# A four-layer block on eight cores: expert weights of layer 1 spread by DMA as fp32 rows, borders between stages without branches, and a reordered front

### Which function is being tuned?

```python
def _L1_ffn_ref(hidden_states, router_w, expert_bias, w_gate, w_down, w_gate_shared, w_down_shared):
    NUM_EXPERTS, TOP_K, ROUTED_SCALE, HIDDEN, INTER = 160, 8, 2.5, 128, 64
    x = hidden_states.reshape(-1, H)
    probs = jax.nn.sigmoid(x @ router_w.T + expert_bias[None, :])
    top_w, top_idx = jax.lax.top_k(probs, TOP_K)
    top_w = top_w / (jnp.sum(top_w, axis=-1, keepdims=True) + 1e-09) * ROUTED_SCALE
    combine = jnp.zeros((T, NUM_EXPERTS)).at[jnp.arange(T)[:, None], top_idx].set(top_w)
    h1 = jax.nn.silu(jnp.einsum('th,eih->eti', x, w_gate))
    h1w = h1 * combine.T[:, :, None]
    routed = jnp.einsum('eti,ehi->th', h1w, w_down)
    return (routed + jax.nn.silu(x @ w_gate_shared.T) @ w_down_shared.T).reshape(B, S, H)
```

### What was edited?

Layer 1: the router's weights stay fp32. TensorE turns them in four pieces inside `linear_attention`, ScalarE copies them into rows, SP stores them to a table in DRAM, and for each group of eight experts (four blocks) two transfers read four rows each and write them to 64 partitions each: 1 MB into one of four slots in SBUF. VectorE multiplies from the slot. The bf16 split on VectorE, the 0/1 matrix and the four bf16 products per group are gone. The first 54 of the 81 expert blocks are loaded in `mamba_scan`, in place of the first 27 in `linear_attention`.

```diff
 class WideRouter:
-        step(dve.tensor_tensor(weight[:, :, :], weight[:, :, :], per_token(recip), ALU.mult))
-        yield
-        dve.wait_ge(self.parts_zero, 1)
-        step(dve.tensor_copy(part[0], by_row(weight)))
-        step(dve.tensor_tensor(by_row(rest), by_row(weight), part[0], ALU.subtract))
-        yield
-        step(dve.tensor_copy(part[1], by_row(rest)))
-        dve.tensor_tensor(part[2], by_row(rest), part[1], ALU.subtract).then_inc(self.parts_ready, 1)
-        dve.wait_ge(self.parts_ready, 1)
+        dve.tensor_tensor(weight[:, :, :], weight[:, :, :], per_token(recip), ALU.mult).then_inc(self.weight_ready, 1)
+        dve.wait_ge(self.weight_ready, 1)
+    def sync_store(self, sp, c):
+        sp.wait_ge(self.rows_ready, 2 * (c + 1))
+        for rows, (begin, end) in zip(self.rows, self.heads):
+            dst = bass.AP(self.table.tensor, (c * self.E + begin // 2) * CH,
+                          [[CH, (end - begin) // 2], [self.E // 2 * CH, 2], [1, CH]])
+            sp.dma_start(dst, rows[:, c * CH:(c + 1) * CH]).then_inc(self.stored[c], 16)
 class WideExperts:
-    EARLY = 3 * PART
+    EARLY = 6 * PART
+    SLOTS = 4
+    def sync_spread(self, sp, n):
+        c, quad = divmod(n, self.QUADS)
+        if quad == 0:
+            self.router.wait_stored(sp, c)
+        half = P // 2
+        for a in range(2):
+            row = c * self.router.E + a * self.WEIGHTED + quad * self.QUAD
+            src = bass.AP(self.router.table.tensor, row * CH, [[0, half], [1, self.QUAD * CH]])
+            sp.dma_start(self.slot(n)[a * half:(a + 1) * half, :, :].rearrange("p i t -> p (i t)"), src
+                         ).then_inc(self.slot_in[n % self.SLOTS], 16)
 linear_attention:
+                router.sync_store(sp, 0)
+                experts.sync_spread(sp, 0)
+                router.sync_store(sp, 1)
 finish_linear:
+                for n in range(1, experts.SLOTS):
+                    experts.sync_spread(sp, n)
                 experts.load_parts(sp, late, experts.EARLY, NB)
                 prefetch(sp)
+                for n in range(experts.SLOTS, NC * experts.QUADS):
+                    c, quad = divmod(n - experts.SLOTS, experts.QUADS)
+                    sp.wait_ge(hid_ready, c * NB + (quad + 1) * QUAD)
+                    experts.sync_spread(sp, n)
-                router.tensor_turn(pe, pw)
                 for k in range(N):
-                    if r < experts.WEIGHTED and r % QUAD == 1:
-                        spread(k)
                     if k >= LAG:
                         down(k - LAG)
-                router.scalar_rows(act, pw, comb)
-                        dve.wait_ge(spread_mm, c * (experts.WEIGHTED // QUAD) + r // QUAD + 1)
-                        dve.tensor_tensor(hid[:, k % BUF, :], pw[:, r % QUAD, :], sg[:, k % BUF, :],
+                        n = c * experts.QUADS + r // QUAD
+                        if r % QUAD == 0:
+                            experts.wait_slot(dve, n)
+                        dve.tensor_tensor(hid[:, k % BUF, :], experts.slot(n)[:, r % QUAD, :], sg[:, k % BUF, :],
                                           ALU.mult).then_inc(hid_ready, 1)
```

```diff
+    def border(self):
+        self.borders += 1
+        arrived = self.nc.alloc_semaphore(f"arrived{self.borders}")
+        self.nc.clear_and_free_semaphores([*self.ended, *self.passed])
+        for eng in (self.nc.sync, self.nc.tensor, self.nc.scalar, self.nc.vector, self.nc.gpsimd):
+            eng.drain().then_inc(arrived, 1)
+            wait_apart(eng, arrived, self.ENGINES)
+        self.ended, self.passed, self.last = [], self.last, [arrived]
-        with nc.Block() as block:
+        with nc.engines() as block:
```

```diff
-                product(0)
-                product(1)
...
-                    product(2 + h)
+                    product(2 * h)
+                    product(2 * h + 1)
...
-                for k in range(BEFORE + 1, AMONG):
-                    product(k)
-                    next(turns, None)
+                for _ in turns:
+                    pass
+                angles.vector_end(dve)
...
-                angles.vector_end(dve)
```

```diff
-                    router.spread(sp)
+                    router.spread(sp, 0, CH, 0)
+                    for hh in range(GH):
+                        sp.wait_ge(mrow_in[hh], 32)
                     stacks.load(sp, 3)
+                    router.spread(sp, CH, CH, 1)
```

More of the change, by code:

```diff
@@ L43, with __init__, sync, tensor @@
 CLOCK_STEPS, CLOCK_TAIL, CLOCK_SCAN, CLOCK_FIRST = 8, 16, 16, 24
+class Core:
+    ENGINES = 5
+    def __init__(self, nc):
+        self.nc = nc
+        self.sbuf_tensor, self.psum_tensor, self.dram_tensor = nc.sbuf_tensor, nc.psum_tensor, nc.dram_tensor
+        self.alloc_semaphore = nc.alloc_semaphore
+        self.borders, self.ended, self.last, self.passed = 0, [], [], []
+    def sync(self, f):
+        f(self.nc.sync)
+    def tensor(self, f):
+        f(self.nc.tensor)
+    def scalar(self, f):
+        f(self.nc.scalar)
+    def vector(self, f):
+        f(self.nc.vector)
+    def gpsimd(self, f):
+        f(self.nc.gpsimd)
+    def border(self):
[6 more added lines that the diff above has]
+        self.ended, self.passed, self.last = [], self.last, [arrived]
+    @contextmanager
+    def engines(self, last=False):
+        yield self
+        if last:
+            self.nc.all_engine_barrier()
+        else:
+            self.border()
+    def end(self):
+        self.nc.clear_and_free_semaphores([*self.passed, *self.last, *self.ended])
 @contextmanager
@@ L203, in cut @@
             return t[:, c * CH:(c + 1) * CH]
-        with nc.Block() as block:
+        with nc.engines() as block:
             @block.sync
             def _(sp):
[L208 to L211, removed]
+                for c in range(NC):
                     load(sp, x_in[c], [(cut(x, c), cut(io["x"], c))])
@@ L524, in _ @@
                 act.activation(parts[SP:2 * SP, :], rest[:, :], ACT.Copy).then_inc(mid_ready, 1)
-                for k in range(AMONG + 3, N):
+                for k in range(BEFORE + 3, N):
                     silu(k)
@@ L845, in __init__ @@
         self.lin, self.sc, self.low = (sb(n, [P, TT, E]) for n in ("lin", "sc", "low"))
-        self.weight, self.rest = self.sc, self.lin
+        self.weight = self.sc
+        self.heads = [(0, P), (P, E)]
+        self.rows = [t[0:e - b, :, :].rearrange("p t e -> p (t e)")[:, 0:T]
+                     for t, (b, e) in zip((self.lin, self.low), self.heads)]
         self.top8, self.total, self.recip = sb("top8", [P, TT, self.TOP]), sb("total", [P, TT]), sb("recip", [P, TT])
-        self.parts = sb("parts", [P, TT, self.GROUPS * self.TILES, self.TILE], BF16)
         self.logit_mm, self.lin_ready, self.sc_ready = (sem(n) for n in ("logit_mm", "lin_ready", "sc_ready"))
[L850 to L854, removed]
+        self.steps, self.weight_ready = sem("r_steps"), sem("weight_ready")
+        self.turned, self.rows_ready = sem("turned"), sem("rows_ready")
+        self.stored = [sem(f"stored{c}") for c in range(NC)]
     def tensor_logits(self, pe, banks):
@@ L874, in vector @@
     def vector(self, dve):
-        E, TT, weight, rest, total, recip = self.E, self.TT, self.weight, self.rest, self.total, self.recip
+        E, TT, weight, total, recip = self.E, self.TT, self.weight, self.total, self.recip
         def per_token(t):
             return t[:, :].unsqueeze(2).to_broadcast([P, TT, E])
[L881 to L885, removed]
         step = Steps(dve, self.steps)
@@ L930, in linear_attention, with tensor_turn @@
-def linear_attention(nc, io, xn, s, angles, router, linear, load_weights):
+        dve.tensor_tensor(weight[:, :, :], weight[:, :, :], per_token(recip), ALU.mult).then_inc(self.weight_ready, 1)
+        dve.wait_ge(self.weight_ready, 1)
+    def tensor_turn(self, pe, bank, i):
+        part, c = self.PIECES[i]
+        begin, end = self.heads[part]
+        pe.wait_ge(self.weight_ready, 1)
+        for t in range(CH // P):
+            mm = pe.transpose(bank[0:end - begin, t * P:(t + 1) * P], self.weight[:, c * (CH // P) + t, begin:end],
+                              self.io["sb_ident"][:, :])
+        mm.then_inc(self.turned, 1)
@@ new lines, in scalar_rows @@
+    def scalar_rows(self, act, bank, i):
+        part, c = self.PIECES[i]
+        begin, end = self.heads[part]
+        act.wait_ge(self.turned, i + 1)
+        act.activation(self.rows[part][:, c * CH:(c + 1) * CH], bank[0:end - begin, :], ACT.Copy
+                       ).then_inc(self.rows_ready, 1)
+    def sync_store(self, sp, c):
[4 more added lines that the diff above has]
+            sp.dma_start(dst, rows[:, c * CH:(c + 1) * CH]).then_inc(self.stored[c], 16)
@@ L934, in linear_attention, with wait_stored @@
+    def wait_stored(self, eng, c):
+        eng.wait_ge(self.stored[c], 16 * len(self.rows))
+def linear_attention(nc, io, xn, s, angles, router, linear, experts):
     G = 2
@@ L1036, in _ @@
```

(40 more changed lines are left out.)

141 lines of the change are left out of this document (60 added, 81 removed).

### Where does the old version spend its time?

How to read it: one execution, slowest core, us unless ns; L and a number is a source line. 1 busy time by engine, 2 the same in 40 slices (tenths; PEclk the granted TensorE clock), 3 DMA queues, 4 the chain that set the end, 5 groups by cost and what they waited for, 6 DMA issues and landing times. The chain is left out here.

```text
span 1195.4 us, 12636 instructions; the slowest of 8 cores (1183.4 to 1195.4 us)
## 1 busy us (share of the span) xinstructions
PE 1050.6 (88%) x4002; PEld 420.6 (35%) x4002; DVE 697.2 (58%) x1208; ACT 520.4 (44%) x895; POOL 271.3 (23%) x414
## 2 busy tenths in 40 slices
PE   7878888898999999999995887999999565899995
PEld 4322222564333444344453321222222142344432
DVE  7579999574333333333334576777795174677723
ACT  4456656403224333433333434556666541144451
POOL 0047775500000000000000521323332010444421
PEclk8888999887887999999997867999999886999998
DMA  4301000304300000000004356000000055700000
GB/s 107 73 0 28 1 1 0 124 2 129 121 1 0 1 1 0 1 1 1 1 1 119 72 83 143 4 5 4 8 5 8 8 139 161 228 1 6 6 6 15
DMA packets 21010, 48.19 MB, mean 40 GB/s; under 512 B 8233, under 2 KB 11242, under 8 KB 18786
## 3 DMA queue, kind: packets, MB, share of 16 engines
q1 hardware_dynamic: 19192, 46.56, 14.9%
q10 hardware_dynamic: 216, 0.66, 0.3%
q0 software_dynamic: 1536, 0.16, 0.1%
HBM read 42.48 MB, written 3.16 MB: 38 GB/s over the span
## 5 line engine op out<-in xcount | busy, mean ns | idle before, releaser
L2533 ACT ACTIVATE a_prob<-a_score 128x512 f32<-128x512 f32 (+3 forms) x384 | 184.3, 546 | 124.4 <-PE a_score L2488 85.7
L1374 DVE TENSOR_TENSOR f_hid<-f_pw,f_sg 128x512 f32<-128x512 f32 x160 | 106.9, 689 | 210.8 <-PE f_pw L1222 106.9
L2578 DVE TENSOR_REDUCE a_mx<-a_ring 128x1 f32<-128x512 f32 x288 | 186.8, 684 | 50.0 <-PE a_ring L2471 48.5
L1315 ACT ACTIVATE f_sg<-f_pg 128x512 f32<-128x512 f32 x162 | 96.2, 597 | 200.9 <-PE f_pg L1262 200.8
L2471 PE MATMUL a_ring<-e_kst,e_qst 72*128 72x512 bf16 x352 | 136.2, 401 | 18.1 <-DVE a_mx L2573 5.9
L2488 PE MATMUL a_score<-e_qst,e_kst 75*128 75x512 bf16 (+3 forms) x384 | 136.4, 371 | 11.9 <-DMA e_qst<-a_mrow 7.5
L1231 PE MATMUL f_acc<-f_hid,f_late 128*128 128x512 f32 x216 | 115.3, 618 | 0.0
L1262 PE MATMUL f_pg<-xn,f_late 128*128 128x512 f32 x216 | 113.5, 608 | 1.9 <-ACT f_sg L1315 1.9
L1949 POOL MEMSET vst<- 128x2048 f32 x2 | 3.6, 1806 | 434.8 <-POOLq L64 434.8
L2505 PE MATMUL a_acc<-a_prob,vst 128*32 128x512 f32 (+3 forms) x768 | 97.6, 581 | 0.1
L2471 PEld LDWEIGHTS a_ring<-e_kst,e_qst 72*128 72x128 bf16 x352 | 35.1, 101 | 130.8 <-DVE a_mx L2578 63.0
(11 more groups left out here) (369 smaller groups left out, 1456.7 us busy)
## 6 DMA issues: line engine op xcount, KB each, us to landing
e_w<-in_e_w SPq DMA_DIRECT2D x10, 768.0 KB, 15.1
f_late<-in_e_w SPq DMA_DIRECT2D x6, 1152.0 KB, 15.2
wide<-table SPq DMA_DIRECT2D x24, 256.0 KB, 11.7
e_early<-in_e_w SPq DMA_DIRECT2D x3, 1152.0 KB, 10.5
wide<-table SPq DMA_DIRECT2D x16, 128.0 KB
e_qst<-scratch2q SPq DMA_DIRECT2D x9, 192.0 KB
e_kst<-scratch2k SPq DMA_DIRECT2D x27, 64.0 KB
e_kst<-scratch3k SPq DMA_DIRECT2D x27, 64.0 KB
```

The lines of the kernel that those rows point to most:

```text
L1315: act.activation(sg[:, k % BUF, :], pg[:, k % 2, :], ACT.Silu).then_inc(sg_ready, 1)
L1374: dve.tensor_tensor(hid[:, k % BUF, :], pw[:, r % QUAD, :], sg[:, k % BUF, :], ALU.mult).then_inc(hid_ready, 1)
L2533: act.activation(prob[:, g % 2, hh, lows[g]:CH], score[:, n % NSC, 0:CH - lows[g]], ACT.Exp, scale=scale).then_inc(prob_ready, 1)
L2578: dve.tensor_reduce(mx[:, hh, qt, half:half + 1], slot[:, 0:k1 - k0], AX.X, ALU.max).then_inc(ring.emptied, 1)
```

### How long did it take before?

| | |
|---|---|
| median of 3 runs | 1196.3 us (1196.06 to 1300.67) |
| the profiled execution | 1197.18 us, span of its slowest core 1195.4 us |
| spans of the 8 cores | 1183.4 to 1195.4 us |
| mean granted TensorE clock of a core | 0.909 to 0.921 |
| PE / DVE / ACT / POOL busy | 1050.6 / 697.2 / 520.4 / 271.3 us |
| DMA | 48.19 MB, mean 40 GB/s |
| `finish_linear` | about 281 to 632 us of the span, PE busy nearly throughout |
| granted clock inside it | 0.81 in most of 300 to 390 us, 1.00 from 390 to 620 us |
| last two angle operations of `mamba_front` on DVE | 2.17 us from 83.60 and 2.35 us from 85.81; the border follows, PE starts at 89.78 |
| border into `finish_linear` | last ACT work ends at 279.39, PE starts at 280.76 |
| border out of `finish_linear` | last DVE work ends at 630.76, PE starts at 632.75 |

### What did the forecast say?

The prediction took TensorE as the bound in the loop over the expert blocks. Its terms summed to minus 43 us, so 1153 us; it predicted 1152 us, range 1130 to 1175, chance 0.86 of over 2% faster.

### Faster or slower?

The kernel now needs 5.2% less time.

The changed kernel takes 1133.8 us (median; 1197.3 us for the kernel before beside it). The ratio is 0.948, 95% interval [0.946, 0.950]: faster by 5.2%, or 63.5 us.

The account below looks back on a forecast made before the run.

Parts of the forecast that it names:

- start of the expert stage: Before ScalarE's first Silu there, its 3.77 us copy of the turned weights goes, with TensorE having little to do: minus 4 us.
- spread products: In the expert loop, four bf16 products cost 0.52 us per group on TensorE's path, 40 groups: minus 21 us.
- borders: About nine borders between stages, of 1.4 to 2 us, each lose half a microsecond or more: minus 6 us.
- layer 2: TensorE stands still behind a transfer of maxima sharing DMA engines with the broadcast; holding back its second half: minus 8 us.
- front: One of its two last angle operations of over 2 us goes, the other moves off its end: minus 4 us.
- linear attention: The bf16 split leaves VectorE there, turning and copying four fp32 pieces comes in: minus 2 us.
- The broadcast keeps ahead: In the expert loop, new traffic of 1 MB per 6.9 us group, about 150 GB/s; four slots should keep ahead.
- The way to 1235 us: Broadcasts of 8 cores reach only 130 GB/s, groups take 8 us, TensorE stops and its clock falls; slower, chance 0.03.
- late first slot: At the start of the expert blocks, the first broadcast slot may come late: plus 2 us.

### Why was the prediction right in its direction and in most of its sum, and which steps it missed?

The forecast was 1152 us (1130 to 1175), 44 us less; measured were 1133.8 us, 63.5 us less. The time is inside the range, but 18 us under the forecast. Two steps of the sum failed: it has no term for the low clock of TensorE, which was worth 20 us, and its gain at the start of the expert stage didn't come.

**The main cause.** Half of the gain comes from the stage of the 160 experts, where TensorE is the bound: 348.8 us before, 317.8 us after, -31.0 us of -60.3 us on the mean of the cores. Two things of about equal size did it there. The bf16 products that spread the weights were on TensorE's path: with only these left out of the kernel before it took 1176.6 and 1178.5 us, 18 to 20 us less, and the stage was 18.2 us shorter. And TensorE's granted clock was 0.81 on all cores of the profiled execution before, for some 160 us of the linear attention and the experts, and 1.00 after: with the load of the expert blocks alone put back into the linear attention, the changed kernel took 1154.1 us, 20 us more, and the cores whose clock fell were 21.7 us slower in these two stages than the others of the same run, 15.0 us of it in the stage of the experts. The load itself cost nothing that shows: the cores whose clock stayed up had spans of 1124.4 us on the mean, against 1127.3 us in the changed kernel. Why the clock falls on a core and not on its neighbour under the same load stays open.

**The step that failed: the sum has no term for the clock.** The prediction went from its terms straight to "minus 43 us", as if every product kept the clock it had. The table of the kernel before had the row "0.81 in most of 300 to 390 us, 1.00 from 390 to 620 us": the same products, 23% slower for no reason that the program shows. That a fifth of TensorE's speed was missing there, and that the change moves the load that ran at a DMA share of 1.03 when the clock fell (224 to 228 us), could be read, if not as a term then as a wider low side. The 20 us measured afterwards would have made the sum minus 63 us. That the other terms come near the forecast as a sum is in part luck: spread products, borders, layer 2 and front measured about 47 us together where 39 us were forecast, and the terms of the linear attention and of the start of the experts, 4 us together, brought nothing. The parts were measured in different kernels, on the slowest core or on the mean, and so add up to the 63.5 us only roughly.

**The spread products, forecast -21 us: right.** They measured 18 to 20 us. The gap between gate products around a group gave 0.52 us, the stage without them 0.47 us per group.

**The broadcast keeps ahead, forecast as the likely case: right.** 150 GB/s are moved at a DMA share of about 0.7, TensorE is busy for 20.00 of 20 us in the loop, and of the 160 multiplies of the slowest core only the first waited for a transfer, a small load and not a broadcast. The way to 1235 us, broadcasts of 130 GB/s, didn't come.

**The borders, forecast -6 us: the mechanism right, the size off.** With the old borders back the kernel took 1146.8 us in the run whose clocks stayed up, 13.0 us more; the cores that kept their clock in another such run were 11.4 us longer on the mean. The forecast took about 0.7 us off each of nine borders, out of 1.4 to 2 us that it saw; measured are 1.3 to 1.4 us off each, and the new border at the end of the experts leaves 0.2 us of 2.0. One of the two borders that it read was smaller than it said: into the expert stage VectorE worked until 279.67 us, so 1.1 us were left and not 1.4.

**Layer 2, forecast -8 us: the mechanism right, the size too small.** With the old order of transfers back the kernel took 1145.4 us, about 12 us more. The wait itself is 5.8 us, and behind it the clock is at 0.50 for 10 us and more. The Trainium skill, page "TensorE: Matmul & The Clock Gate", section "HAM oscillation — how this bites in real kernels", describes this: a wait for a transfer lets the clock gate close, and the products that follow start at half rate. The traces here agree: 0.67 in the window of the wait, 0.50 in the one after it. The page "DMA: Bandwidth & Descriptors" of the Trainium skill, section "Issuing engines are not separate DMA queues", says that transfers of different engines end up on the same 16 DMA engines and interleave there. The trace agrees: before the change, the 3 KB transfer that GpSimd issued at 727.2 us was waited for until 736.5 us while SyncE's transfers kept the DMA engines at a share of 0.54 to 0.78, against a median of 1.7 us for its kind.

**The front, forecast -4 us: right in size.** The scan starts 5.9 us sooner, and 3.5 us sooner with the old borders in both. No run has the new order of the front by itself, so which of its parts brought this isn't shown.

**The linear attention, forecast -2 us for the bf16 split that leaves and the turning that comes in: nothing beyond the clock and the border.** Up to the first gate product of the experts it went from 64.0 to 56.1 us, and half of that is the clock: in the kernel before with the early load alone, where all cores kept their clock, it took 60.3 us. Of that, 3.2 us are the turning products, which stood at the start of the expert stage and now run inside this one; without them it took 57.0 us. The 0.9 us from there to 56.1 us are no more than a border.

**The start of the expert stage, forecast -4 us for ScalarE's copy, with +2 us for a late first slot: wrong.** The turning products and the copy went, and nothing was gained: from the stage's first product on TensorE to the first down product it is 8.1 us before and 8.9 us after, on the mean of the cores. VectorE's first multiply waits for five small loads that are issued when the stage begins. On the slowest core it waited for the last of them until 277.1 us, and it did so before as well (until 288.6 us, with 7.8 us of idle time). The row that the forecast was read from had only ScalarE's copy, and the wait that ended last was another. Holding back the other slots until slot 0 had landed changed nothing that can be seen (1133.5 to 1139.1 us).

### What carries over to other kernels?

Read the granted clock stretch by stretch before pricing anything that TensorE bounds, and ask of each stretch below 1.00 whether the change touches what runs beside it; on eight cores the slowest sets the time, so a low clock that comes to two cores in some executions counts in full. Work that an idle DMA queue can do (here 42 MB of broadcasts at 150 GB/s) was free here once the loop ran, but not where small and urgent loads travelled with it: look at what a consumer waits for last, not only at what the change removes. A border of stages has a price of its own: here the one with branches and a barrier costs 1.3 to 1.4 us more than the straight one, and nine of them were a fifth of the gain.

### What did the runs show of the hardware?

TensorE's granted clock can stay at 0.81 of full speed, between the levels of 0.50 and 1.00, for some 160 us while TensorE is busy throughout. It comes and goes by pairs of cores (2 and 3, 4 and 5, with 0 and 1, 6 and 7 spared in one execution of one program). In the linear attention it started where TensorE, VectorE and GpSimd were all busy. A weight load of about 300 GB/s beside them made it frequent: under 0.925 of mean clock in 124 of 144 cores of the kernel before, none of 24 in the changed kernel, and in the kernel before with the load moved a pair of cores in five of nine runs. But with the old borders back it also came to a pair of cores with the DMA engines idle, so the load is neither needed nor enough, and what decides it stays open. Nor does the changed order exclude it: single runs of two variants that keep the new load and the new borders (the old order of layer 2's transfers; one wait added ahead of the slots) took 1151.0 to 1164.3 us, with two to four cores at a mean clock of 0.918 to 0.928. The same level shows in other stages and for longer: in one execution with that wait added, cores 6 and 7 were at 0.81 from 26 to 513 us and cores 4 and 5 from 686 us to the end, but for short falls to 0.50; on core 6 GpSimd was idle where it began. Whether the borders matter is open too: with the old ones back two of three runs had a pair of cores at the low clock, against none of three of the changed kernel. Later stretches with TensorE busy and the DMA engines at a share of 0.99 kept 1.00.
